# Sharing the last low parts of attention between GpSimd and VectorE, copying the context's low parts on ScalarE, and adding fillers on TensorE, in a decoder layer on 8 cores

## The chip, the cores and the metric

The kernel runs on all 8 cores of one Trainium2 chip. Each core computes one half (256 rows) of one of the four sequences and shares nothing with the others. The metric is device time in microseconds of the slowest core. A core has five engines with a queue each: TensorE (PE, matrix products into PSUM; PEld are its weight loads), VectorE (DVE), ScalarE (ACT), GpSimd (POOL) and SyncE (SP, which issues DMAs here). An engine works its queue in order, and engines wait for each other through semaphores.

## The reference

```python
x = x + self_attention(layernorm(x))     # 32 heads, 8 key/value groups, 8-bit activations, ternary weights, RoPE, no mask
x = x + cross_attention(layernorm(x), context)   # 64 context tokens, masked
x = x + expert(layernorm(x))             # 8 experts of rank 16, the top one per token

def _bitlinear(x, w):                    # Wq, Wk, Wv, Wo of the self attention
    return jnp.einsum('...i,oi->...o', _act_quant(x), _weight_quant(w))

def _act_quant(x):                       # one scale per token: 127 / its largest magnitude
    scale = QB / jnp.clip(jnp.max(jnp.abs(x), axis=-1, keepdims=True), 1e-05, None)
    return jnp.clip(jnp.round(x * scale), -QB - 1, QB) / scale

scores = einsum('bgrqd,bgkd->bgrqk', q, k) / sqrt(32);  attn = softmax(scores)
out = einsum('bgrqk,bgkd->bgrqd', attn, v);  return _bitlinear(out, Wo)
```

x is 4 x 512 x 1024, the context 4 x 64 x 1024, all in fp32. The output projection of the self attention quantises each token by its largest magnitude over all heads, so it can't start before the last pair of heads is done.

## The kernel before

There are two blocks, and all engines meet between them. **`project`** normalises the tokens, quantises them and the weights, and computes keys, values and queries. **`attend_and_finish`** does the rest.

**The steps of attention.** Heads are taken in pairs (16 pairs, `h`), two pairs to a key/value group; a step is one pair and one chunk `c` of 128 keys, 64 steps in all (`STEPS`). In a step TensorE computes the scores of the chunk (L1080), 128 x 512 (two heads of 256 rows), into one of two banks; ScalarE takes the exponential into `pt` (L1385). The exponential is used as a bf16 high part, read in place, and an fp16 low part, `lo = pt - high`, which VectorE (L1638) or GpSimd (L1562) computes: `low_of(h)` says which chunks of a pair fall to which. Two pairs later TensorE multiplies both parts with the values (`weigh`, L1094 to L1096), a quarter of the queries per step, and VectorE divides by the sum (`divide`, L1644 and L1646) into `att`. `weigh` of a pair waits for all its low parts and for the division two pairs back (`o_free`).

Beside it, in the same steps: the score maxima of later pairs (TensorE L1052, VectorE L1634), which are turned and laid down as a row (TensorE L1059, ScalarE L1374) and copied by DMA to where the scores of the next group use them, so steps 8, 16, ... 56 wait for such a DMA; pieces of the later weights, which are scaled on ScalarE (L1390, L1403), cut on VectorE (L1652, L1658) and rounded to fp16 on GpSimd (L1569), a piece every fourth step; and, in steps 23 to 46 (`CTX_AT`, `CTX_STEPS`), the products of the context with its key and value weights (L1109, L1111).

**The context's parts.** ScalarE copies those products to SBUF in step 48 (L1493) and makes the high half in step 49 (L1496); GpSimd makes the low half in step 53 (L1576, `CTX_LOW_AT`). Each half is then laid out by 18 small copies (`context_parts`): 16 of 32 partitions x 128 elements for the keys, two of 64 x 256 for the values. The low ones are GpSimd's (`context_low`, L1550), two a step from step 54 on, the high ones ScalarE's (`context_high`, L1411), after the steps. The cross attention needs all 36.

**The end of attention.** Before, `LOW_ALONE` is 13: all low parts of pairs 13 to 15 are VectorE's, and GpSimd's wait in step 53 is for the last of its own. VectorE reduces the largest magnitude per token of the first 12 pairs in step 59 (`oam2`, L1786), and after the last division that of the last four (`oam`, L1796); from the two come the token scales (`o_scale`, L1800). Then the tokens are scaled (L1804), turned (L1153), laid out by ScalarE (`lay_out`, L1421), projected with `Wo` (L1168), added and normalised; the normalised tokens are turned and laid out again (`lay_z`, L1428), multiplied with the query weights (L1142, `queries`, L1437), and the cross attention follows.

**Fillers.** `keep_warm` issues products whose result nobody reads (L107). In `project` 24 follow the first turn of the queries (`cos_done` 1) and 12 the last (`cos_done` 4). In the attention `HEAD_FILLS` gives those ahead of step 0, and `fills_at(step)` those in each `weigh`: none in steps 23 to 46, one where maxima are computed in the same step, two from step 50 on. `weigh` starts with pair 2's step 8; steps 0 to 7 have none.

The order on each engine is written out by hand, as the loops over `step` show.

## Time and profile before

| | us |
|---|---|
| median of the 3 runs shown | 281.83 (275.23 to 283.44) |
| the profiled execution | 276.69 |
| its span (core 2, the slowest) | 274.6 |
| the other cores | 269.3 to 273.0 |

| core 2 | busy us | share of the span |
|---|---|---|
| PE | 220.4 | 80% |
| VectorE | 211.3 | 77% |
| ScalarE | 156.2 | 57% |
| GpSimd | 139.1 | 51% |

The span runs from the first to the last instruction of a core; the program's time is that of the slowest core with what lies around its span. Busy shares are means over stages that differ: they say which engine to look at, and the rows of a stage say what it waits for. The chain that ended last runs through PE for 34% of the span and through VectorE for 29%.

### The profile page before, as it was taken

The numbers are of one execution on the slowest core, as the hardware profiler recorded it, in microseconds if no ns is written. First come the engines' busy times: TensorE is split into PE (matmuls) and PEld (weight loads), VectorE is DVE, ScalarE is ACT, GpSimd is POOL, SyncE is SP. The second block draws the span as 40 slices with busy tenths as digits, with TensorE's granted clock in tenths as the row PEclk, the third lists the DMA queues.
The fourth block names the chain that finished last, engine by engine and source line by source line (L and its number), as shares of the span: only waits on it lengthen the run. The fifth ranks groups of instructions, "written<-read, shape, count | busy, mean of one in ns | idle before, by whom it ended". The sixth has DMA issues, their size and how long they took to land.

```text
span 274.6 us, 5529 instructions; the slowest of 8 cores (269.3 to 274.6 us)
## 1 busy us (share of the span) xinstructions
PE 220.4 (80%) x2178; PEld 142.3 (52%) x2178; DVE 211.3 (77%) x402; ACT 156.2 (57%) x250; POOL 139.1 (51%) x164
## 2 busy tenths in 40 slices
PE   5501279996967688899998978789989999979984
PEld 2101266442422245676775646545979975734651
DVE  0749984799789999986899989795896744691774
ACT  0395673954447899945896785544827644340210
POOL 0002894787502274974688688613298749011030
PEclk9999999997999979975999999799999999998999
DMA  5999999000089631222224339382000000000004
GB/s 108 311 341 296 316 319 310 20 0 0 0 243 231 232 101 47 80 79 77 79 79 126 107 86 322 132 271 113 4 2 2 0 2 2 0 0 2 0 0 154
DMA packets 11612, 31.55 MB, mean 115 GB/s; under 512 B 4162, under 2 KB 4546, under 8 KB 10948
## 3 DMA queue, kind: packets, MB, share of 16 engines
q1 hardware_dynamic: 11008, 31.07, 36.4%
q8 instruction: 17, 0.28, 0.5%
q10 hardware_dynamic: 580, 0.14, 0.2%
q14 instruction: 7, 0.06, 0.1%
HBM read 30.14 MB, written 1.05 MB: 114 GB/s over the span
## 4 chain that ended last, share of the span: by engine, by line
PE 34%; DVE 29%; ACT 6%; issue 2%; DMA 1%; SPq 0%; DVEq 0%
PE a_psO L1142 8%; DVE a_nm L1634 8%; DVE a_lo L1638 7%; PE a_psM L1142 4%; PE a_psM L1168 3%; PE a_psM L1052 2%; PE a_psS L1080 2%; DVE a_raw L1658 2%; PE a_psC L1142 2%; DMA a_st<-a_ms 1%; PE a_psC L1109 1%; DVE a_pt L1687 1%; DVE wq_lo L1652 1%; DVE wq_late_lo L1667 1%; PE a_psS L1153 1%
## 5 line engine op out<-in xcount | busy, mean ns | idle before, releaser
L1562 POOL TENSOR_TENSOR a_lo<-a_pt 128x512 f16<-128x512 f32 x34 | 39.5, 1173 | 29.7 <-ACT a_pt L1385 29.6
L1385 ACT ACTIVATE a_pt<-a_psS 128x512 f32<-128x512 f32 x64 | 36.7, 587 | 15.1 <-PE a_psS L1080 14.8
L1634 DVE TENSOR_REDUCE a_nm<-a_psM 128x1 f16<-128x512 f32 x60 | 39.8, 685 | 5.8 <-PE a_psM L1052 5.5
L1080 PE MATMUL a_psS<-a_st 97*128 97x512 f16 x64 | 26.1, 407 | 4.7 <-ACT a_pt L1385 3.0
L1094 PE MATMUL a_psO<-heads,a_pt 128*128 128x33 f16 x256 | 26.3, 183 | 2.0 <-DVE xt L1646 2.0
L1638 DVE TENSOR_TENSOR a_lo<-a_pt 128x512 f16<-128x512 f32 x30 | 26.7, 908 | 0.0
L1052 PE MATMUL a_psM<-a_st 96*128 96x512 f16 x60 | 24.0, 412 | 3.3 <-DVE a_nm L1634 3.0
L1094 PEld LDWEIGHTS a_psO<-heads,a_pt 128*128 128x128 bf16 x256 | 22.6, 100 | 7.4 <-issue 3.7
L1096 PE MATMUL a_psO<-heads,a_lo 128*128 128x33 f16 x256 | 25.9, 181 | 0.0
L1095 PE MATMUL a_psO<-heads,a_pt 128*128 128x32 f16 x256 | 25.9, 180 | 0.0
L1095 PEld LDWEIGHTS a_psO<-heads,a_pt 128*128 128x128 bf16 x256 | 21.6, 100 | 4.9 <-issue 1.4
L1096 PEld LDWEIGHTS a_psO<-heads,a_lo 128*128 128x128 f16 x256 | 21.2, 98 | 0.0
L1695 DVE TENSOR_TENSOR a_st<-a_psS,a_st 128x512 f16<-128x512 f32 (+1 forms) x16 | 8.8, 552 | 14.3 <-ACT a_st L1428 14.3
L1428 ACT ACTIVATE a_st<-a_psS 128x512 f16<-128x512 f32 (+1 forms) x16 | 7.8, 490 | 20.8 <-PE a_psS L1234 16.4
L1591 POOL TENSOR_TENSOR va<-va,seed 128x1 f32<-128x1 f32 x4 | 0.8, 188 | 32.0 <-DVE seed L1681 32.0
L1369 ACT ACTIVATE a_st<-a_psT 96x1024 f16<-96x1024 f16 (+1 forms) x16 | 12.7, 795 | 7.2 <-PE a_psT L1043 7.2
L496 POOL TENSOR_SCALAR p_raw_v<-p_raw_v,wr 128x2048 f32<-128x2048 f32 x1 | 2.0, 1976 | 24.7 <-DVE wr L609 24.7
L107 PE MATMUL a_psO<-heads,id 128*128 128x380 f16 x46 | 13.1, 333 | 1.5 <-DVE xt L1646 1.5
L1569 POOL TENSOR_SCALAR Wo<-a_raw 128x1024 f16<-128x1024 f32 x8 | 9.5, 1183 | 5.6 <-DVE a_raw L1658 5.5
L316 PE MATMUL p_psT<-id,p_y 128*128 128x128 f32 x32 | 6.0, 349 | 7.6 <-POOL p_y L492 5.5
L1142 PE MATMUL a_psO<-a_zT_hi,wq_late_hi 128*128 128x128 f16 x64 | 10.9, 219 | 1.0 <-DVE a_lo L1710 1.0
L107 PE MATMUL p_psT<-p_Wt 128*128 128x512 f16 x36 | 9.6, 436 | 2.4 <-DVE p_turn_s L631 2.4
(307 smaller groups left out, 706.7 us busy)
## 6 DMA issues: line engine op xcount, KB each, us to landing
p_raw_q<-wqT SPq DMA_DIRECT2D x8, 512.0 KB, 23.0
a_raw<-woT SPq DMA_DIRECT2D x8, 512.0 KB, 3.6
xt<-x SPq DMA_DIRECT2D x4, 512.0 KB, 8.6
Wo<-wo_nat SPq DMA_DIRECT2D x4, 512.0 KB, 22.6
a_raw<-wq SPq DMA_DIRECT2D x4, 512.0 KB, 6.7
a_pt<-wout SPq DMA_DIRECT2D x4, 512.0 KB, 7.1
a_raw<-wout SPq DMA_DIRECT2D x3, 512.0 KB, 8.4
p_nat_k<-wk_nat SPq DMA_DIRECT2D x1, 1024.0 KB, 13.2
```

The source lines that it names most:

```text
L107: pe.matmul(bank, lhs, rhs, start=True, stop=True)
L1052: pe.matmul(bank[:], st[0:96, g % ST_RING, 1 + pr, t * P:(t + 1) * P], st[0:96, g % ST_RING, 0, :], start=True, stop=True).then_inc(m_full, 1)
L1080: pe.matmul(psS[step % 2][:], st[0:97, g % ST_RING, 0, c * P:(c + 1) * P], st[0:97, g % ST_RING, 1 + pr, :], start=True, stop=True).then_i ...
L1094: pe.matmul(bank[:, t, :], pt_hi[h % 3][:, c, q], Vs[:, c, g, 0:DH + 1], start=(c == 0), stop=False)
L1095: pe.matmul(bank[:, t, 0:DH], pt_hi[h % 3][:, c, q], Vs[:, c, g, DH + 1:], start=False, stop=False)
L1096: mm = pe.matmul(bank[:, t, :], lo[:, h % 3, c, q], Vs[:, c, g, 0:DH + 1], start=False, stop=(c == NT - 1))
L1142: mm = pe.matmul(bank, l, r, start=(first and i == 0), stop=(last and i == len(terms) - 1))
L1369: act.activation(st[0:96, g % ST_RING, first:first + num, :].rearrange("p a q -> p (a q)"), psT[0:96, 0:num * S], ACT.Copy).then_inc(t_fre ...
L1385: act.activation(pt[:, h % 3, c, :], psS[step % 2][:], ACT.Exp).then_inc(s_free, 1)
L1562: ins = pool.tensor_tensor(lo[:, h % 3, c, :], pt[:, h % 3, c, :], pt_hi[h % 3][:, c, :], ALU.subtract)
L1634: dve.tensor_reduce(nm[:, g % 2, t, pr:pr + 1], bank_of(w)[0][:], AX.X, ALU.max, negate=True).then_inc(m_free, 1)
L1638: ins = dve.tensor_tensor(lo[:, h % 3, c, :], pt[:, h % 3, c, :], pt_hi[h % 3][:, c, :], ALU.subtract)
```

## The change

- `project`: 16 fillers into another bank start as soon as the values are read (`kv_free`), then 16 instead of 24 behind the first turn, 12 as before behind the last.
- Attention: `HEAD_FILLS` gives three more; steps 0 to 7 get one filler each; `fills_at` returns 0 only in steps 39 to 46, so steps 23 to 38 get one each.
- `low_of`: pairs 13 and 14 give chunks 1 and 3 to GpSimd, pair 15 chunk 1; pair 12 gives three chunks to GpSimd instead of two.
- The context's low copies go from GpSimd to ScalarE, two behind the exponential of each step from 54 to 62. Their source is still made by GpSimd in step 53, without its wait for its earlier low parts; behind it in the queue stand the later low parts.
- 14 instead of 4 of the context's high copies stand ahead of the first `lay_out`, and the other four ahead of `lay_z`.
- The first reduce of the token maxima takes 8 pairs in step 46 instead of 12 in step 59, so the last takes 8 instead of 4.

```diff
-WARM_PROJECT = (24, 12)
+WARM_PROJECT = (16, 12)
-HEAD_FILLS = (0, 4, 2, 2)
+HEAD_FILLS = (0, 4, 3, 4)
...
+            pe.wait_ge(kv_free, NT)
+            keep_warm(pe, WARM_PROJECT[0], psA[:, 1], Wt[:, 0, 0:P], Wt[:, 0, 0:S])
             pe.wait_ge(cos_done, 1)
             keep_warm(pe, WARM_PROJECT[0], psT[0][:], Wt[:, 0, 0:P], Wt[:, 0, 0:S])
...
 def fills_at(step):
-    if CTX_AT <= step < CTX_AT + CTX_STEPS:
+    if CTX_AT + CTX_STEPS * 2 // 3 <= step < CTX_AT + CTX_STEPS:
         return 0
     return 1 if rows_at(step) else 2
...
-EARLY_PAIRS = HP - 4
+EARLY_PAIRS, EARLY_AT = HP - 8, STEPS - 18
...
-def dve_chunks(h):
-    return 2 if h % 2 == 1 and h < HP * KC // (2 * KC - 2) or h == HP - 4 else 1
 def low_of(h):
-    n = NT if h >= LOW_ALONE else dve_chunks(h)
-    return tuple(range(n)), tuple(range(n, NT))
+    if h == HP - 1:
+        pool = (1,)
+    elif h >= LOW_ALONE:
+        pool = (1, 3)
+    else:
+        pool = (2, 3) if h % 2 == 1 and h < HP * KC // (2 * KC - 2) else (1, 2, 3)
+    return tuple(c for c in range(NT) if c not in pool), pool
...
                     pe.wait_ge(lo_dve, h + 1)
-                    pe.wait_ge(lo_pool, min(h + 1, LOW_ALONE))
+                    pe.wait_ge(lo_pool, h + 1)
...
+                if h < 2:
+                    fill(1)
                 if h >= 2:
                     weigh(h - 2, c, fills=fills_at(step))
...
+            def context_low(first, last):
+                act.wait_ge(ctx_split, 3)
+                act.wait_ge(zeroed, 7)
+                for _, (src, dst) in context_parts[first:last]:
+                    act.activation(dst, src, ACT.Copy).then_inc(ctx_lo, 1)
...
+                if step > CTX_LOW_AT:
+                    first = CTX_LOW_STEP * (step - CTX_LOW_AT - 1)
+                    context_low(first, min(first + CTX_LOW_STEP, len(context_parts)))
                 if step == CTX_OUT:
...
             late_high(1)
-            context_high(0, 4)
+            context_high(0, 14)
             lay_out(0)
             late_high(2)
             lay_out(1)
             late_high(3)
-            context_high(4, 8)
+            context_high(14, len(context_parts))
             lay_z("ln", 0)
-            context_high(8, len(context_parts))
             queries(0, 0)
...
                 if step == CTX_LOW_AT:
-                    pool.wait_ge(lo_pool, LOW_ALONE)
                     pool.wait_ge(ctx_split, 2)
                     pool.tensor_tensor(flat[1][:], ctx_kv[:], flat[0][:], ALU.subtract).then_inc(ctx_split, 1)
-                    pool.wait_ge(ctx_split, 3)
-                if step > CTX_LOW_AT:
-                    first = CTX_LOW_STEP * (step - CTX_LOW_AT - 1)
-                    for j in range(first, min(first + CTX_LOW_STEP, len(context_parts))):
-                        context_low(j)
...
-                if 1 <= h <= LOW_ALONE and c < dve_chunks(h - 1):
+                if 1 <= h <= LOW_ALONE and c in low_of(h - 1)[0]:
                     low(h - 1, c)
-                if step > NT * LOW_ALONE:
+                if step > NT * LOW_ALONE and (step - 1) % NT in low_of((step - 1) // NT)[0]:
                     low(*divmod(step - 1, NT))
...
-                if step == STEPS - 5:
+                if step == EARLY_AT:
                     dve.wait_ge(o_free, EARLY_PAIRS)
```

## Rows read from the trace of the kernel before

**Rows 1.** The cores: span, mean granted clock of TensorE.
```profile
core 2: 274.6 us, clock 0.956
core 4: 273.0 us, clock 0.944
```
**Rows 2.** Stretches of core 2 (steps 0-7, 23-30, 52-63): length, each engine's busy time, clock, DMA.
```profile
74.20:95.00 20.80, 14.12 (x96) 6.26 (x96) 19.30 (x40) 13.58 (x22) 4.42 (x4) 1.00 0.80 229
118.90:132.50 13.60, 13.45 (x153) 9.27 (x149) 10.24 (x22) 7.99 (x14) 6.95 (x8) 0.62 0.25 78
158.90:172.50 13.60, 10.80 (x186) 7.33 (x182) 12.38 (x18) 9.27 (x16) 12.07 (x18) 1.00 0.72 233
```
**Rows 3.** The same view of core 4: steps 23 to 30, steps 31 to 38.
```profile
120.80:130.60 9.80, 9.80 (x150) 7.17 (x147) 9.01 (x20) 7.24 (x14) 6.43 (x7) 0.90 0.39 109
130.70:139.80 9.10, 9.10 (x146) 6.82 (x145) 8.73 (x17) 8.41 (x14) 7.30 (x8) 1.00 0.42 119
```
**Rows 4.** Timeline of core 2, end of `project`: start, length, instruction [idle before, releaser].
```profile
64.25 9.63 PE L107 MATMUL p_psT<-p_Wt 128*128 128x512 f16 x36 [2.37 <-DVE p_turn_s L631]
69.33 0.47 DVE L631 SCALAR_TENSOR_TENSOR p_turn_s<-p_psA,p_sx_q,p_sn 128x256 f32<-128x256 f32 x1
70.69 2.00 DVE L713 TENSOR_TENSOR heads<-p_turn_c,heads 128x512 f16<-128x512 f32 x2
74.21 0.06 DVE L1628 MEMSET a_magic<- 128x1 f32 x1 [1.52 <-PEq L150]
```
**Rows 5.** Timeline of core 2, TensorE: a product of 512 columns, a filler, the next.
```profile
154.82 0.38 PE L1052 MATMUL a_psM<-a_st 96*128 96x512 f16 x1
155.04 0.32 PE L107 MATMUL a_psO<-heads,id 128*128 128x380 f16 x1
155.20 0.18 PE L1094 MATMUL a_psO<-heads,a_pt 128*128 128x33 f16 x1
```
**Rows 6.** Timeline of core 2, ScalarE, from step 52 to the first queries.
```profile
159.99 1.65 ACT L1385 ACTIVATE a_pt<-a_psS 128x512 f32<-128x512 f32 x3
...
162.38 1.23 ACT L1403 ACTIVATE a_raw<-a_raw,a_magic,wr 128x1024 f32<-128x1024 f32 x1
...
171.88 0.60 ACT L1385 ACTIVATE a_pt<-a_psS 128x512 f32<-128x512 f32 x1 [0.25 <-PE a_psS L1080]
...
181.05 0.60 ACT L1421 ACTIVATE a_lo<-a_psS 128x512 f16<-128x512 f32 x1 [5.50 <-PE a_psS L1153]
...
192.44 2.62 ACT L1411 ACTIVATE kB_hi<-a_ctx_hi 32x128 f16<-32x128 f16 x8
195.08 0.87 ACT L1411 ACTIVATE vB_hi<-a_ctx_hi 64x256 f16<-64x256 f16 x2
```
**Rows 7.** Timeline of core 2, GpSimd, steps 50 to 53.
```profile
158.38 2.47 POOL L1562 TENSOR_TENSOR a_lo<-a_pt 128x512 f16<-128x512 f32 x2
161.49 1.42 POOL L1569 TENSOR_SCALAR Wo<-a_raw 128x1024 f16<-128x1024 f32 x1 [0.64 <-DVE a_raw L1658]
162.88 1.34 POOL L1576 TENSOR_TENSOR a_ctx_lo<-ctx_kv,a_ctx_hi 128x384 f16<-128x384 f32 x1
```
**Rows 8.** Timeline of core 2, VectorE: low parts, one maximum, the two token reduces.
```profile
122.37 0.68 DVE L1638 TENSOR_TENSOR a_lo<-a_pt 128x512 f16<-128x512 f32 x1
...
155.24 0.69 DVE L1634 TENSOR_REDUCE a_nm<-a_psM 128x1 f16<-128x512 f32 x1 [0.44 <-PE a_psM L1052]
...
161.32 3.44 DVE L1638 TENSOR_TENSOR a_lo<-a_pt 128x512 f16<-128x512 f32 x3
...
169.94 1.74 DVE L1786 TENSOR_REDUCE a_oam<-xt 128x2 f32<-128x1536 f32 x1
...
174.00 1.41 DVE L1638 TENSOR_TENSOR a_lo<-a_pt 128x512 f16<-128x512 f32 x2
...
178.10 0.69 DVE L1796 TENSOR_REDUCE a_oam<-xt 128x2 f32<-128x512 f32 x1
```
**Rows 9.** Timeline of core 2, TensorE: the last product of the first queries.
```profile
195.49 0.22 PE L1142 MATMUL a_psO<-a_zT_hi,wq_lo 128*128 128x128 f16 x1
```

More of the change, by code:

```diff
@@ L1546, in clear_context @@
                 pool.wait_ge(zeroed, 7)
-            def context_low(i):
-                _, (src, dst) = context_parts[i]
-                pool.tensor_copy(dst, src).then_inc(ctx_lo, 1)
-                pool.wait_ge(ctx_lo, i + 1)
             ch = Chain(pool, pool_links)
@@ L1570, in _ @@
                                            ALU.add).then_inc(done[i % RAW_RING], 1)
-                        if step > CTX_LOW_AT:
-                            pool.wait_ge(done[i % RAW_RING], i // RAW_RING + 1)
                 if step == CTX_LOW_AT:
-                    pool.wait_ge(lo_pool, LOW_ALONE)
                     pool.wait_ge(ctx_split, 2)
                     pool.tensor_tensor(flat[1][:], ctx_kv[:], flat[0][:], ALU.subtract).then_inc(ctx_split, 1)
-                    pool.wait_ge(ctx_split, 3)
-                if step > CTX_LOW_AT:
-                    first = CTX_LOW_STEP * (step - CTX_LOW_AT - 1)
-                    for j in range(first, min(first + CTX_LOW_STEP, len(context_parts))):
-                        context_low(j)
             pool.wait_ge(o_scale, 1)
```

## The prediction

> **What bounds the kernel now.** First the spans of the cores: the program ends with its slowest core, core 2 at 274.6 us, and core 4 stands at 273.0 [rows 1]. The profiled execution took 276.69 us, so 2.1 us lie around the span. Then core 2 by stage [rows 2]: in no stage is one engine the bound throughout. In attention steps 0 to 7 VectorE is busy 19.3 of 20.8 us, TensorE 14.1. Steps 23 to 30 took 13.6 us there, at a mean clock of 0.62, that is partly at 1.2 GHz; core 4 needed 9.8 us for them, and 9.10 for steps 31 to 38 at full clock, with TensorE busy all of it [rows 3]. From step 52 on VectorE is the busiest, 12.4 of 13.6 us. So each edit is costed in its own stage.
>
> **The end of the projection.** TensorE starts its 36 fillers at 64.25, 2.37 us after its last product, and is done at 73.88; VectorE's last work ends at 72.69, and its first instruction of the next block waits for TensorE's queue [rows 4]. So the fillers end the block. A product of 512 columns holds TensorE 0.22 us at full clock (154.82 to 155.04 in [rows 5]); 36 of them are 7.9 us, and these took 9.63, so some ran at 1.2 GHz, behind the idle 2.37. After the change 16 fillers start behind that last product on `kv_free`, at about 61.9; they and the next 16 take 7.0 us, to 68.9. The last 12 still wait for the fourth turn, at 69.80 [rows 4], and end at 72.5. Then VectorE at 72.69 ends the block: 1.2 us gained, on every core. Bounds: 1.5 (everything that the wait shows) and 0 (the clock falls all the same). I take **-1.2**.
>
> **More fillers at the head.** Three more before the first maxima and eight in steps 0 to 7, 0.22 us each, go where TensorE is idle 6.7 us in 20.8 and VectorE isn't [rows 2]: **0**. Were that cover gone, 11 x 0.22 = 2.4 us.
>
> **Fillers in steps 23 to 38.** One filler of 380 columns per step, which holds TensorE 0.16 us (its start to the next product's) [rows 5]. In steps 31 to 38 TensorE has no idle time [rows 3], so 8 x 0.16 = 1.3 us is added in full. In steps 23 to 30 core 4 has none either, but its clock of 0.90 says that a part ran at 1.2 GHz, which more products may end sooner: I take 0.9 of 1.3. Sum for a core like core 4: **+2.2** (bounds +2.6 and 0). Core 2 has more to win: if its 13.6 us become 9.8, it gets 3.8 back and pays 2.6, **-1.2**; if the clock stays low, each of the eight fillers there costs twice as much, 2.6 + 1.3 = +3.9.
>
> **Token maxima early.** The reduce of 2 x 768 elements took 1.74 us and the last one of 2 x 256 took 0.69 [rows 8]; that is 1.05 us per 1,024 elements, so 2 x 512 take 1.2 us. One such leaves step 59 and one comes in at step 46, where VectorE idles 0.44 us for TensorE ahead of a maximum [rows 8]: steps 47 to 51 run some 0.7 us late. At the very end 1.2 replaces 0.69 on the path: +0.5.
>
> **The end of attention, steps 49 to 63.** Before, VectorE sets the pace: its low parts take 1.15 us each there (3.44 for three), against 0.68 where one stands alone [rows 8]. Six of its 14 low parts go (one of pair 12, two each of 13 and 14, one of 15), and 1.74 us of reduce. That side is relieved by some 6 x 0.9 + 1.7 = 7 us and is not the bound any more. What it is handed to is:
>
> - *GpSimd.* It gets low part 1 of pair 12 in step 49 and part 1 of pair 13 in step 53, and both stand in its queue ahead of the split of the context (L1576). Before, its two low parts of pair 12 end at 160.85, the rounding runs 161.49 to 162.91, the split 162.88 to 164.22 [rows 7]. After: pair 12 ends at about 161.6 (1.04 to 1.24 later, less an idle gap; the 0.7 us from step 46 falls into it), then pair 13 (its exponential ends at 161.7) to 162.9, rounding 1.3 to 164.2, split 1.34: 165.5.
> - *ScalarE.* Its exponentials of steps 52 to 54 start at 159.99 [rows 6] and now at 160.7, the last ending at 162.3. Then, in step 54, it waits for that split: **3.2 us of stall**, with all later exponentials queued behind it, and TensorE's scores behind those (two banks). Bounds 2.6 (GpSimd at 1.04 each) and 4. Then the 18 copies: 8 of the high copies took 2.62 us, 0.327 each, and two of the wide ones 0.87 [rows 6]; the low ones have the same shape, so 16 x 0.327 + 0.87 = 6.1 us. Beside them 9 exponentials at a pitch of 0.5 (three in 1.65) and one scaling of 1.1 (1.23 less overlap) [rows 6]. 165.5 + 6.1 + 4.5 + 1.1 = 177.2, and 177.4 at the end of the last one.
> - *The last low part* (VectorE, 0.69) then ends at 178.1; before, at 175.41 [rows 8]. +2.7, and with the longer last reduce **+3.2**. What follows the last low part (the last pair's products, its division) is as before. If ScalarE stalled not at all, 177.4 would be 174.2, and the sum of this stage 0; if TensorE came out of the 3 us wait at 1.2 GHz, about +1 more.
>
> **Context high copies.** Ten of them stand between `lay_z` and the first queries, 192.44 to 195.95 [rows 6], and the chain of waits runs through them. They look worth 3.5 us. But the products that those queries read end at 195.71 [rows 9], and ScalarE is free for them at 195.95: **-0.2**. Their new place is covered: before the first layout of the output ScalarE is idle 5.50 us [rows 6]; ten more copies take 3.3. That cover is thin, since ScalarE comes 4.9 us later out of the steps (its exponentials ended at 172.48 [rows 6]) and the layout only 3.2 later: 5.5 - 1.7 - 3.3 = 0.5 us left.
>
> **The sum.** Core 2: -1.2 + 0 - 1.2 + 3.2 - 0.2 = +0.6. A core without a long stretch at 1.2 GHz to win back, core 4: -1.2 + 2.2 + 3.2 - 0.2 = +4.0, 273.0 to 277.0; it becomes the slowest, and with the 2.1 us around it gives **279.0 us**, +0.8% on 276.69. The runs shown go from 275.23 to 283.44 with a median of 281.83, 5.1 over the profiled one; the forecast is on the profiled one's footing, and the upper end of the range allows for such a spread.
>
> **A rule against the change.** A low part that takes 0.68 us alone took 1.15 while GpSimd rounded and split [rows 7, 8]: the two engines don't run side by side there. The Trainium skill ("SBUF — State Buffer", section "Who interferes with whom") says why: a VectorE instruction with two inputs in SBUF and a GpSimd instruction that reads SBUF exclude each other, the later one waiting for the whole of the earlier. By that rule sharing low parts between the two buys no parallel time. My sum already has GpSimd at 1.2 to 1.3 an instruction.
>
> **Rivals.**
> 1. *The context steps stay at 1.2 GHz* (ends slower). Place: steps 23 to 30. For it: the clock of 0.62 there with TensorE busy 13.45 of 13.6 us [rows 2], so being busy did not bring it back. Against: core 4 came out of it sooner [rows 3], and the fillers are wide. Core 2 then: 276.69 - 1.2 + 3.9 + 3.2 - 0.2 = 282.4. It decides if the low clock lasts through four or more steps. Chance 0.18.
> 2. *ScalarE is not held* (the split comes before step 54's exponential ends, or VectorE's relief carries through): the stage gives 0 instead of +3.2, 275.8; with full clock in the context steps too (core 4's 9.8 us become 9.1) 275.1. Against: GpSimd's queue, where every entry ahead of the split has a row. Chance 0.20.
> 3. *The two engines exclude each other fully* (the rule above). Between steps 52 and 54 VectorE has two low parts and a clip, 0.6 each: 1.8 us into GpSimd's queue, of which about 0.7 is in my durations. The split is 1.1 later, and the time 280.1. Chance 0.07.
> 4. *The high copies were the path after all*, so that the whole 3.5 us comes back: 275.7. Against: rows 9. Chance 0.05.
>
> The forecast has 0.50. Faster by over 2% (about what a measurement of this kernel can tell from no change; under 271.2) needs rivals 2 and 4 together and the clock as well: 0.06. Slower by over 2% (above 282.2) takes half of rival 1, a fifth of the forecast's own spread (the clock at the end of attention, a slower core) and a little of 3: 0.22. Within: 0.72. Range: 273.5 (rival 2, less 1 us for the clock) to 285 (rival 1 with the spread of the runs).
>
> **What would show it.** The next block starts 1.2 us earlier. ScalarE shows an idle gap of about 3 us in step 54, ended by GpSimd's split, and then copies between all exponentials, one step per 1.15 us. GpSimd's split ends some 1.3 us later against step 52. From the first exponential of step 52 to the token scale (L1800), 19.7 us before, takes about 23. Steps 31 to 38 take 10.4 instead of 9.1 us. The last reduce takes 1.2 us. The forecast is wrong if that gap is under 1 us, if steps 31 to 38 don't lengthen, or if the queries come 3 us earlier against the token scale.

## The result and the profile after

The changed kernel took 277.28 us in the median of 20 runs, the kernel before 277.08 in 20 runs beside it. The ratio is 1.0056, with a 95% interval of 1.0033 to 1.0079: 0.6% slower, less than the 2% that counts as a difference, but clear of the noise. Ratios leave out executions in which one half of the chip's cores ran at a lower clock, which a median over all runs holds, so the two can differ. The median of 281.83 us that was shown ahead of the prediction rested on three runs; 277.08 rests on twenty.

The profiled execution took 277.36 us. Its cores, against [rows 1]:

```profile
core 1: 275.5 us, clock 0.962
core 2: 273.5 us, clock 0.961
core 4: 274.3 us, clock 0.961
```

Over all eight cores the spans went from 269.3 to 274.6 before to 271.9 to 275.5: the mean core lost 2.6 us (271.0 to 273.6), the slowest only 0.9. So the change also narrowed the spread: between the slowest and the fastest core lie 3.6 us in the mean of the executions compared, and 5 to 7 us in those of the kernel before that the experiments were timed against.

Core 2 by stage, columns as in [rows 2]: steps 0 to 7, 23 to 30, 31 to 38, 39 to 46, 52 to 63.

```profile
70.25:91.05 20.80, 15.96 (x106) 7.15 (x106) 19.08 (x40) 13.58 (x22) 4.42 (x4) 1.00 0.73 229
115.50:128.70 13.20, 13.20 (x158) 9.06 (x155) 9.72 (x19) 7.95 (x14) 7.31 (x8) 0.74 0.28 81
128.70:139.00 10.30, 10.30 (x154) 7.60 (x154) 9.42 (x17) 8.56 (x14) 7.50 (x8) 1.00 0.37 103
139.00:149.60 10.60, 10.60 (x135) 7.16 (x135) 8.74 (x18) 7.48 (x12) 8.79 (x9) 1.00 0.36 102
156.30:174.90 18.60, 13.39 (x213) 8.75 (x211) 8.80 (x14) 13.75 (x32) 11.01 (x10) 0.82 0.62 198
```

The last stretch is the loss: 18.6 us where it was 13.6 [rows 2]. ScalarE is now its busiest engine with 13.75 us, VectorE fell from 12.38 to 8.80, and neither fills the stretch. Steps 31 to 38 took 10.3 instead of 9.10 us [rows 3], but steps 39 to 46 took 10.6, with TensorE busy throughout. In the kernel before they took longer, on core 4:

```profile
139.80:151.60 11.80, 10.83 (x135) 7.10 (x135) 10.87 (x19) 7.89 (x12) 9.52 (x10) 1.00 0.32 91
```

The end of the projection on core 2 after, timeline, against [rows 4]: the idle 2.37 us ahead of the fillers is gone, and the block ends with the rotation.

```profile
58.91 3.61 PE L107 MATMUL p_psA<-p_Wt 128*128 128x512 f16 x16
62.36 3.62 PE L107 MATMUL p_psT<-p_Wt 128*128 128x512 f16 x16
67.08 2.76 PE L107 MATMUL p_psT<-p_Wt 128*128 128x512 f16 x12 [1.10 <-DVE p_turn_s L633]
67.91 2.00 DVE L715 TENSOR_TENSOR heads<-p_turn_c,heads 128x512 f16<-128x512 f32 x2
70.25 0.06 DVE L1627 MEMSET a_magic<- 128x1 f32 x1 [0.34 <-PEq L150]
```

The waits of core 2 after, from 155 to 180 us: engine, line, the releaser, total, times, longest. ScalarE's first low copy waits 4.2 us for GpSimd's split, and through the exponentials queued behind it TensorE's scores (L1082) and VectorE's clip (L1657) wait as well.

```profile
DVE a_raw L1657 <- ACT a_raw L1407: 4.6, 2, 4.2
...
ACT kB_lo L1421 <- POOL a_ctx_lo L1580: 4.2, 1, 4.2
PE a_psS L1082 <- ACT a_pt L1389: 4.1, 2, 3.1
```

The same stretch in the timeline (GpSimd, ScalarE, VectorE), against [rows 6 to 8]:

```profile
155.46 4.36 POOL L1569 TENSOR_TENSOR a_lo<-a_pt 128x512 f16<-128x512 f32 x3
159.79 1.48 POOL L1576 TENSOR_SCALAR Wo<-a_raw 128x1024 f16<-128x1024 f32 x1
161.24 0.90 POOL L1580 TENSOR_TENSOR a_ctx_lo<-ctx_kv,a_ctx_hi 128x384 f16<-128x384 f32 x1
...
156.28 1.65 ACT L1389 ACTIVATE a_pt<-a_psS 128x512 f32<-128x512 f32 x3
162.18 0.64 ACT L1421 ACTIVATE kB_lo<-a_ctx_lo 32x128 f16<-32x128 f16 x2 [4.24 <-POOL a_ctx_lo L1580]
162.72 0.57 ACT L1389 ACTIVATE a_pt<-a_psS 128x512 f32<-128x512 f32 x1
...
167.01 0.64 ACT L1421 ACTIVATE kB_lo<-a_ctx_lo 32x128 f16<-32x128 f16 x2
...
168.29 0.64 ACT L1421 ACTIVATE kB_lo<-a_ctx_lo 32x128 f16<-32x128 f16 x2
...
178.21 1.22 DVE L1795 TENSOR_REDUCE a_oam<-xt 128x2 f32<-128x1024 f32 x1
...
180.13 0.23 DVE L1799 TENSOR_SCALAR a_osq<-a_osq,cst 128x2 f32<-128x2 f32 x1
```

Three low parts on GpSimd took 1.45 us each, then came the round, then the split. After the wait every step costs one pair of copies and one exponential in turn (167.01 to 168.29), 1.28 us. The best single measure of the end of attention is **from the start of step 52's first exponential to the end of the token scale** (L1800 before, L1799 here): 156.28 to 180.36, 24.1 us. It is 24.05 to 24.11 on all eight cores, and 19.57 to 19.74 before (20.52 on core 4). This stretch is called *the tail* below. On core 2 before it runs from 159.99 [rows 6] to the end of this line:

```profile
179.49 0.23 DVE L1800 TENSOR_SCALAR a_osq<-a_osq,cst 128x2 f32<-128x2 f32 x1
```

### The profile page after: what moved, and what is told of

The parts are those of the page before. It is cut to its first block, busy times and chain, and to the rows that moved or that the text cites. A ratio compares the mean times of both kernels' runs of the same rounds, so it can differ in the third digit from the quotient of the medians.

```text
span 275.5 us, 5606 instructions; the slowest of 8 cores (271.9 to 275.5 us)
## 1 busy us (share of the span) xinstructions
PE 223.4 (81%) x2213; PEld 144.6 (52%) x2213; DVE 206.0 (75%) x396; ACT 162.1 (59%) x268; POOL 135.8 (49%) x152
## 3 DMA queue, kind: packets, MB, share of 16 engines
HBM read 30.14 MB, written 1.05 MB: 113 GB/s over the span
## 4 chain that ended last, share of the span: by engine, by line
PE 43%; DVE 15%; ACT 8%; POOL 3%; issue 3%; ACTq 0%; DVEq 0%
PE a_psO L1144 9%; PE a_psM L1144 4%; DVE a_nm L1633 4%; PE a_psM L1054 3%; PE a_psM L1170 3%; PE a_psS L1082 3%; ACT a_pt L1389 3%; POOL a_lo L1569 2%; PE a_psC L1111 2%; PE a_psC L1144 2%; PE a_psC L107 2%; PE a_psC L1113 2%; PE a_psO L107 2%; PE a_psS L1155 1%; ACT kB_lo L1421 1%
## 5 line engine op out<-in xcount | busy, mean ns | idle before, releaser
L1569 POOL TENSOR_TENSOR a_lo<-a_pt 128x512 f16<-128x512 f32 x40 | 46.3, 1169 | 37.5 <-ACT a_pt L1389 37.3
L1389 ACT ACTIVATE a_pt<-a_psS 128x512 f32<-128x512 f32 x64 | 37.0, 588 | 10.9 <-PE a_psS L1082 10.6
L1082 PE MATMUL a_psS<-a_st 97*128 97x512 f16 x64 | 26.4, 412 | 7.2 <-ACT a_pt L1389 7.2
L1637 DVE TENSOR_TENSOR a_lo<-a_pt 128x512 f16<-128x512 f32 x24 | 21.4, 890 | 5.4 <-ACT a_pt L1389 5.4
L1054 PE MATMUL a_psM<-a_st 96*128 96x512 f16 x60 | 22.9, 394 | 2.0 <-DVE a_nm L1633 1.5
L107 PE MATMUL a_psO<-heads,id 128*128 128x380 f16 x62 | 20.5, 370 | 0.5 <-DVE xt L1645 0.5
L1082 PEld LDWEIGHTS a_psS<-a_st 97*128 97x128 f16 x64 | 7.4, 116 | 9.5 <-ACT a_pt L1389 8.7
L1462 ACT ACTIVATE a_junk<-a_junk,a_exp_scale 128x512 f32<-128x512 f32 x8 | 5.8, 722 | 8.7 <-DVE a_junk L1717 8.7
## 6 DMA issues: line engine op xcount, KB each, us to landing
p_raw_q<-wqT SPq DMA_DIRECT2D x8, 512.0 KB, 22.2
```

Source lines behind the costliest of these rows:

```text
L107: pe.matmul(bank, lhs, rhs, start=True, stop=True)
L1054: pe.matmul(bank[:], st[0:96, g % ST_RING, 1 + pr, t * P:(t + 1) * P], st[0:96, g % ST_RING, 0, :], start=True, stop=True).then_inc(m_full, 1)
L1082: pe.matmul(psS[step % 2][:], st[0:97, g % ST_RING, 0, c * P:(c + 1) * P], st[0:97, g % ST_RING, 1 + pr, :], start=True, stop=True).then_i ...
L1389: act.activation(pt[:, h % 3, c, :], psS[step % 2][:], ACT.Exp).then_inc(s_free, 1)
L1569: ins = pool.tensor_tensor(lo[:, h % 3, c, :], pt[:, h % 3, c, :], pt_hi[h % 3][:, c, :], ALU.subtract)
L1637: ins = dve.tensor_tensor(lo[:, h % 3, c, :], pt[:, h % 3, c, :], pt_hi[h % 3][:, c, :], ALU.subtract)
```

## The experiments

Theory: the tail is late because ScalarE is held behind GpSimd's split, whose place in GpSimd's queue is behind the newly shared low parts; the fillers cost little or nothing in the end. Rivals: the fillers of steps 23 to 38 cost it; the copies on ScalarE cost it by themselves; sharing low parts buys no time. Each run is timed against the kernel before, on the same chip.

**1. The split moved ahead.** In the changed kernel, GpSimd's loop:

```diff
+                if step == CTX_SPLIT_AT:      # 50
+                    pool.wait_ge(ctx_split, 2)
+                    pool.tensor_tensor(flat[1][:], ctx_kv[:], flat[0][:], ALU.subtract).then_inc(ctx_split, 1)
                 if c in low_of(h)[1]:
...
-                if step == CTX_LOW_AT:        # 53
-                    pool.wait_ge(ctx_split, 2)
-                    pool.tensor_tensor(flat[1][:], ctx_kv[:], flat[0][:], ALU.subtract).then_inc(ctx_split, 1)
```

> The changed kernel with one instruction moved: GpSimd's split of the context's low part is put at step 50, ahead of its share of the last low parts, instead of at step 53 behind them. Theory (ScalarE is held in step 54 by that split, 4.24 us in the changed kernel's trace, and everything behind it is late by what it waits): the wait goes and some 3 to 4.2 us with it, so 273.1 to 274.3 us against 277.3, about 3 us under the kernel before; ScalarE keeps its 1.28 us a step. Rival 'the copies on ScalarE set the pace themselves': the wait goes but returns as waits of later exps on the last low parts, which GpSimd now starts some 0.9 us later; under 1.5 us is gained, 276 us or more. Rival 'the fillers cost it': no gain, 277.

Measured: 274.04 us, ratio 0.9884 (0.9844 to 0.9924). One instruction moved turns +0.6% into -1.2%. The timeline of core 3:

```profile
157.94 1.35 POOL L1570 TENSOR_TENSOR a_ctx_lo<-ctx_kv,a_ctx_hi 128x384 f16<-128x384 f32 x1
159.24 4.38 POOL L1573 TENSOR_TENSOR a_lo<-a_pt 128x512 f16<-128x512 f32 x3
...
158.77 1.65 ACT L1390 ACTIVATE a_pt<-a_psS 128x512 f32<-128x512 f32 x3
160.31 0.62 ACT L1422 ACTIVATE kB_lo<-a_ctx_lo 32x128 f16<-32x128 f16 x2
...
178.23 0.23 DVE L1800 TENSOR_SCALAR a_osq<-a_osq,cst 128x2 f32<-128x2 f32 x1
```

The copies follow the exponentials without a gap, and the tail is 158.77 to 178.46, 19.69 us: 4.4 less, more than the wait alone, and still only what the kernel before had. The theory holds; the rival that the wait would return elsewhere falls.

**2. The end of attention alone**, in the kernel before:

```diff
-    return 2 if h % 2 == 1 and h < HP * KC // (2 * KC - 2) or h == HP - 4 else 1
+    if h == HP - 1:
+        pool = (1,)
+    elif h >= LOW_ALONE:
+        pool = (1, 3)
...
+                    context_low(first, min(first + CTX_LOW_STEP, len(context_parts)))   # on ScalarE
...
-                        context_low(j)                                                 # on GpSimd
```

> The kernel before with the end-of-attention part alone: the last low parts split between GpSimd and VectorE and the context's low copies on ScalarE; fillers, token maxima and high copies as before. Theory (step 52 to the token scale grew from 19.72 to 24.07 us, 4.35, by this part): 3 to 4.4 us slower than the kernel before, 280 to 281.5 us against 277.1. Rival 'the early token maxima and the thin cover of the high copies make a good part of that': 1 to 2 us slower, 278 to 279. Rival 'the fillers of steps 23 to 38 cost it': no change, 277.

Measured: 280.51 us, ratio 1.0063 (1.0004 to 1.0122). The waits of core 4:

```profile
ACT kB_lo L1417 <- POOL a_ctx_lo L1577: 4.2, 1, 4.2
```

The wait is the same 4.2 us, and the tail is 23.5 to 23.7 us, +3.8. In the executions compared, the mean core went from 271.2 to 274.7 us, +3.5; the time, which is the slowest core's, rose by 0.1 to 3.4 us (the interval of the ratio). So this part makes a loss by itself; the interval is too wide to weigh it closer by time.

**3. The fillers of steps 23 to 38 alone**, in the kernel before:

```diff
-    if CTX_AT <= step < CTX_AT + CTX_STEPS:
+    if CTX_AT + CTX_STEPS * 2 // 3 <= step < CTX_AT + CTX_STEPS:
         return 0
```

> The kernel before with the second filler a step in steps 23 to 38 alone. Prediction on record: steps 31 to 38 become 1.3 us longer and nothing gives it back, so 1 to 2.2 us slower on cores whose clock was high in that stretch, 278 to 279 us. Theory formed since (VectorE falls behind in 31 to 38 and sets the pace in 39 to 46, so a slower TensorE in the first stretch only spares it the wait in the second): steps 31 to 38 +1.2, steps 39 to 46 -1.2, and what is left is steps 23 to 30 (+0.6 where the clock was high, -3 where it was low, as on cores 2 and 7 before): within 0.7 us of 277.1. Rival 'they are what makes the changed kernel slower': 1.5 us or more slower.

Measured: 276.28 us, ratio 0.9961 (0.9926 to 0.9995). Steps 23 to 30, 31 to 38 and 39 to 46 of core 4:

```profile
117.80:128.90 11.10, 11.10 (x158) 7.98 (x155) 8.98 (x17) 7.71 (x14) 6.99 (x8) 0.91 0.25 87
128.90:139.30 10.40, 10.40 (x155) 7.70 (x155) 9.51 (x18) 8.67 (x14) 7.61 (x8) 1.00 0.36 104
139.30:149.70 10.40, 10.40 (x134) 7.06 (x132) 8.60 (x17) 7.40 (x12) 8.70 (x9) 1.00 0.35 103
```

Steps 31 to 38 pay the 1.3 us in full and steps 39 to 46 give 1.4 back, against 9.10 and 11.80 before. In 39 to 46 VectorE had been busy 10.87 us of 11.80, 8.60 now. Some of its work moved into the steps ahead, as the theory says: nine of the score maxima fall into the stage instead of ten. But more than half of what it no longer needs there is shorter instructions: two clips at 0.68 us instead of 1.10 and two low parts at 0.84 instead of 1.05. The rival that these fillers make the kernel slower falls. What puts them on the winning side is the slowest core: in the executions compared the mean core rose from 271.2 to 271.9 us, the slowest fell from 275.3 to 274.3, and in this profile no core took more than 11.1 us for steps 23 to 30. That the fillers keep the clock up there is not shown: cores 2 and 4 of the changed kernel, which has them, took 13.2.

**4. The projection's fillers alone**, in the kernel before:

```diff
-WARM_PROJECT = (24, 12)
+WARM_PROJECT = (16, 12)
...
+            pe.wait_ge(kv_free, NT)
+            keep_warm(pe, WARM_PROJECT[0], psA[:, 1], Wt[:, 0, 0:P], Wt[:, 0, 0:S])
             pe.wait_ge(cos_done, 1)
```

> The kernel before with the change of the projection's fillers alone: 16 of them ahead of the rotation's wait and 16 behind it instead of 24 behind it. Theory: the block's start 1.2 us earlier (12.4 to 11.3 us measured in the changed kernel from the end of the key and value projection), and all of it stays in the end: 275.9 us against 277.1. Rival 'the gain is lost to whatever comes later (the mean of the cores, the clock of the first steps)': under 0.4 us, 276.7 to 277.1.

Measured: 276.24 us, ratio 0.9924 (0.9867 to 0.998), with the block's start 1.15 us earlier as forecast. It brought a second gain that was not forecast. Core 4 before in steps 0 to 7, then core 4 here:

```profile
76.00:96.70 20.70, 16.86 (x87) 7.21 (x87) 17.99 (x38) 13.31 (x22) 3.22 (x4) 0.75 0.81 230
```

```profile
73.60:93.00 19.40, 13.01 (x86) 5.59 (x85) 18.10 (x38) 13.13 (x22) 3.17 (x4) 1.00 0.76 238
```

Four cores before ran a part of these steps at 1.2 GHz and took 17.2 to 17.4 us from the first exponential of step 0 to that of step 8, the others 16.3; here all eight took 16.3. Before, TensorE had been idle for 2.37 us ahead of the project's fillers [rows 4], and the granted clock fell behind that gap (0.68 on core 4 from 65 to 70 us); here it stays at 1.00. Between that fall and the one in steps 0 to 7 core 4 was back at 1.00 (70 to 80 us), and the eighth experiment holds the clock with the gap still there, so that the gap alone decides is not shown.

**5. The end of attention undone**, all the rest of the change kept (the diff of 2 backwards).

> The changed kernel with its end-of-attention part undone (low parts and the context's low copies as in the kernel before), all the rest kept: both fillers, early token maxima, high copies. Theory (the end-of-attention part alone costs, 24.07 us from step 52 to the token scale against 19.72; the rest gains about 1.2 at the projection and 1.1 in the first steps): 273 to 274.5 us, like the kernel with the split moved early (274.0), 1.0 to 1.7% under the kernel before. Rival 'the fillers of steps 23 to 38 or the early token maxima cost a part of the slowdown too': 275.5 to 277. If it comes out clearly under the kernel with the early split, the copies on ScalarE cost even without their wait.

Measured: 274.81 us, ratio 0.9898 (0.9847 to 0.9949), with a tail of 18.5 to 20.0 us. So what lies outside the end of attention is worth 1.0%, and the change lost all of that and 0.6% more at one place. The end thus costs 1.6% on top of the rest, where the second experiment had 0.6% (0.0 to 1.2) for it alone; by the mean core the two are nearer, +4.2 us (269.2 to 273.4) and +3.5.

**6. The low copies late on GpSimd.** The first experiment's kernel, with ScalarE's copies taken out and GpSimd's put behind its last low part:

```diff
-                if step > CTX_LOW_AT:          # ScalarE
-                    context_low(first, min(first + CTX_LOW_STEP, len(context_parts)))
...
+            pool.wait_ge(lo_pool, HP)          # GpSimd, behind the steps
+            for j in range(LOW_BEFORE_Y):       # 5
+                context_low(j)
             pool.wait_ge(o_scale, 1)
             pool.tensor_scalar(y[:, 1, :], att[:, 1, :], osq[:, 1:2], MAGIC, ALU.mult, ALU.add).then_inc(y_pool, 1)
+            pool.wait_ge(y_pool, 1)
+            for j in range(LOW_BEFORE_Y, len(context_parts)):
+                context_low(j)
```

> The changed kernel with the split at step 50 and the context's 18 low copies back on GpSimd, but behind its last low part: 5 there and 13 behind its half of the rounded output. ScalarE then has exps alone, some 0.60 us each instead of 1.28 with the copies. Theory 'ScalarE is the pace once its wait is gone': the exps of steps 55 to 63 are done some 3 to 5 us sooner than with the early split, but VectorE and GpSimd cannot take the low parts that fast: GpSimd's two of a pair are 2 x 1.4 us, so a pair takes some 3 us and not 5.1, and 1.5 to 4 us come off, 270 to 272.5 us. Rival 'low parts on two engines at once are as slow as on VectorE alone (1.46 and 1.17 us side by side, 1.14 and 0.68 alone)': 0 to 1.5 us, 272.5 to 274. Rival 'the copies now collide with VectorE behind the token scale': the token scale comes earlier but the queries' first step does not: 274 or more.

Measured: 271.48 us, ratio 0.9798 (0.9767 to 0.983): **2.0% faster than the kernel before (1.7 to 2.3), the best of all**, with a tail of 17.75 to 17.84 us on every core. Against the 19.69 of the first experiment that is 1.9 us: so much did the copies on ScalarE cost even without their wait, and to that extent the rival 'the copies cost it by themselves' holds. Core 3 from step 52 to GpSimd's last low part, with columns as in [rows 2], and its GpSimd timeline:

```profile
155.50:169.20 13.70, 11.04 (x214) 7.96 (x213) 12.58 (x18) 10.53 (x19) 13.58 (x10) 1.00 0.86 236
```

```profile
156.03 4.38 POOL L1569 TENSOR_TENSOR a_lo<-a_pt 128x512 f16<-128x512 f32 x3
...
161.83 2.91 POOL L1569 TENSOR_TENSOR a_lo<-a_pt 128x512 f16<-128x512 f32 x2
...
169.22 1.67 POOL L1554 COPY kB_lo<-a_ctx_lo 32x128 f16<-32x128 f16 x5
173.52 1.34 POOL L1584 TENSOR_SCALAR a_pt<-xt,a_osq 128x1024 f32<-128x1024 f32 x1 [2.63 <-DVE a_osq L1803]
174.92 5.83 POOL L1554 COPY kB_lo<-a_ctx_lo 32x128 f16<-32x128 f16 x11
```

GpSimd is busy 13.58 us of 13.70 and VectorE 12.58; ScalarE no longer sets the pace, and its last exponential ends 11.2 us behind step 52's first instead of 18.6. The rest of the copies lies behind GpSimd's half of the rounded output, where the queries' first step came no later (16.0 us behind the token scale, as on core 2 of the changed kernel).

**7. Without the fillers of steps 23 to 38**: the first experiment's kernel with the diff of 3 backwards.

> The kernel with the early split without the second filler in steps 23 to 38. Theory (VectorE's backlog takes back what the fillers cost in 31 to 38, and steps 23 to 30 are paid by the clock): the cores' mean is 0.5 to 1.5 us shorter, and the slowest core as it was within 1 us, 273 to 275 us. Rival 'the fillers keep the clock up and so the slowest core': 1 us or more slower than with them, 275 or more. Rival 'they cost their time in full': 271.5 to 272.5.

Measured: 277.27 us, ratio 0.9891 (0.9818 to 0.9965). With these fillers the ratio was 0.9884 (0.9844 to 0.9924), so it tells nothing apart; 11 asks again.

**8. The fillers of the head alone**, in the kernel before:

```diff
-HEAD_FILLS = (0, 4, 2, 2)
+HEAD_FILLS = (0, 4, 3, 4)
...
+                if h < 2:
+                    fill(1)
```

> The kernel before with the fillers of the block's head and of steps 0 to 7 alone. The prediction on record put them at nothing. In the changed kernel steps 0 to 7 take 16.3 us on every core, before 17.2 to 17.4 on the four cores at half clock from 83 to 95 us. Theory (the projection's fillers did that: with them alone all eight cores have 16.3): here the half clock and the 17.3 us stay on some cores, no change, within 0.7 us of 277. Rival 'these fillers hold the clock too': 16.3 on all cores, about 1 us faster.

Measured: 277.44 us, ratio 1.0002 (0.9964 to 1.004). Core 4, steps 0 to 7 and 8 to 15:

```profile
74.10:93.60 19.50, 14.96 (x98) 6.69 (x96) 17.99 (x38) 13.24 (x22) 3.29 (x4) 1.00 0.85 237
93.60:106.70 13.10, 10.63 (x138) 6.76 (x137) 13.04 (x19) 12.20 (x23) 6.62 (x6) 0.87 0.25 80
```

The time is as theory had it, its reason is not: here too steps 0 to 7 run at full clock and take 16.3 us on all eight cores, as the rival said, although the clock fell behind the gap of 2.37 us as before (0.83 on core 4 from 60 to 70 us). But steps 8 to 15 took 12.5 us on average instead of 11.9, and nothing is left of it. That my 0 for the head came out is luck: two effects cancel of which I had neither, and in the whole change the projection's fillers were enough for the clock of steps 0 to 7 by themselves.

**9. The sharing undone**: the sixth experiment's kernel ("the run before last but two" in the text below) with the low parts of the last three pairs all on VectorE, and pair 12's as before.

```diff
-    elif h >= LOW_ALONE:
-        pool = (1, 3)
+    n = NT if h >= LOW_ALONE else dve_chunks(h)
+    return tuple(range(n)), tuple(range(n, NT))
```

> The kernel of the run before last but two (split at step 50, the context's low copies late on GpSimd) with the low parts shared as in the kernel before: all of the last three pairs on VectorE alone. This asks what the sharing itself is worth. With it four low parts take some 2.9 us on two engines (GpSimd 1.46 each, VectorE 1.1 to 1.5 each), alone on VectorE four take 2.7 us (0.68 each) if GpSimd is quiet. Theory 'sharing buys nothing, the two engines slow each other': step 52 to the token scale within 0.8 us of the shared one's 17.8, 270.7 to 272.3 us against 271.5. Rival 'sharing is a real gain': 2 us or more longer, 273.5 or more, since VectorE then has 12 low parts instead of 8 in that stretch. Rival 'they exclude each other fully, and the shared ones pay for it': 1 us or more faster, 270.5 or less.

Measured: 273.97 us, ratio 0.9899 (0.9858 to 0.994), with a tail of 18.5 to 20.0 us. The sharing is worth about 1%, as the rival 'a real gain' has it; my theory that it buys nothing falls. Core 6, from step 52 on, and its timeline on VectorE and GpSimd:

```profile
155.30:169.00 13.70, 10.33 (x201) 7.42 (x200) 13.48 (x22) 8.80 (x15) 7.92 (x9) 1.00 0.76 269
```

```profile
156.51 3.57 DVE L1641 TENSOR_TENSOR a_lo<-a_pt 128x512 f16<-128x512 f32 x3
...
164.67 2.78 DVE L1641 TENSOR_TENSOR a_lo<-a_pt 128x512 f16<-128x512 f32 x4
...
157.46 1.48 POOL L1576 TENSOR_SCALAR Wo<-a_raw 128x1024 f16<-128x1024 f32 x1
163.75 3.16 POOL L1554 COPY kB_lo<-a_ctx_lo 32x128 f16<-32x128 f16 x5
```

VectorE alone is the bound here, 13.48 us of 13.70. Its low parts took 1.19 us each where GpSimd had wide instructions for most of the time and 0.69 beside its narrow copies. I had counted four parts at 0.68 against four shared ones in 2.9 us, but VectorE's divisions and clips come on top of its own parts, while GpSimd's share runs beside those.

**10. Token maxima and high copies alone**, in the kernel before:

```diff
-EARLY_PAIRS = HP - 4
+EARLY_PAIRS, EARLY_AT = HP - 8, STEPS - 18
...
-            context_high(0, 4)
+            context_high(0, 14)
```

> The kernel before with the early token maxima of eight pairs and the regrouped high copies alone. Prediction on record: steps 47 to 51 0.7 us later, the last reduction 0.5 us longer, the queries' first step 0.2 earlier. Theory formed since (the reduction of 1.74 us that stood between the last low parts leaves VectorE's path, and 1.2 instead of 0.7 comes back at the end): step 52 to the token scale 0.5 to 1.2 us shorter, steps 47 to 51 0.2 to 0.7 longer, the queries 0.2 earlier: -1 to +0.3 us, 276 to 277.4. Rival 'on record': +0.7 to +1.2, 277.8 to 278.3.

Measured: 280.51 us, ratio 0.9979 (0.9934 to 1.0025). Steps 48 to 51 took 4.67 instead of 4.48 us, and the tail is 18.8 to 20.0, in the mean 19.3 for 19.8 before. No loss: the theory formed since fits, the +1.2 on record does not.

**11. The sixth kernel without the fillers of steps 23 to 38.**

> The fastest kernel so far (271.5 us: split at step 50, the context's low copies late on GpSimd) without the second filler in steps 23 to 38. The look at the same edit with the copies on ScalarE was spread too wide to tell (ratio to the kernel before 0.982 to 0.997). Theory (steps 23 to 47 take 31.55 us with the fillers and 30.5 without where the clock stays high, but 34.1 without where it falls, against 33.6 with): the cores' mean 0.3 to 1 us shorter, the slowest core the same within 1 us, 270.5 to 272.5 us. Rival 'the fillers keep the slowest core's clock': 1 us or more slower, 272.5 or more. Rival 'they cost their time': 270.3 or less.

Measured: 274.09 us, ratio 0.9868 (0.98 to 0.9936) against 0.9798 with them. Core 4, steps 23 to 30, and the same core of the sixth kernel:

```profile
115.90:129.50 13.60, 13.45 (x152) 9.39 (x149) 10.38 (x22) 8.04 (x14) 6.99 (x8) 0.62 0.28 80
```

```profile
118.20:128.90 10.70, 10.55 (x161) 7.67 (x158) 10.12 (x23) 8.04 (x14) 7.44 (x8) 1.00 0.36 101
```

Where the clock falls in this stretch, the steps take 13.6 us without the fillers; where it holds, 9.5 (core 5: 118.85 to 128.30). With them it is 13.2 and 10.6. Followed on, from the exponential of step 23 to that of step 47, it takes 29.8 to 30.8 us without them and 31.4 to 31.5 with them where the clock holds, 33.9 to 34.5 and 34.0 to 34.3 where it falls, and it fell on three cores in either profile. So the fillers cost the other cores about a microsecond there and hardly change the slow ones. The ratios point to the fillers, by 0.7%, but their intervals overlap, and the two cases of the clock change by core from run to run; what the fillers are worth, and by what, stays open.

**12. The copies on ScalarE alone**, in the kernel before: the diff of 2 without its low parts.

> The kernel before with the context's low copies on ScalarE alone; the low parts of the last three pairs stay on VectorE, and GpSimd has only its rounded piece ahead of the split (1.42 and 1.34 us from 157.7 in the kernel before). Theory (the wait came of the two halves of the change together: the shared low parts stand in GpSimd's queue ahead of the split that the copies wait for): ScalarE waits 0.5 to 1.5 us instead of 4.2, then goes at 1.28 us a step, and its last exp ends some 172.5 on the clock of the profile of before, as late as there on core 2; step 52 to the token scale 19.7 to 21 us against 23.5 with both halves: 277 to 278.4 us. Rival 'the copies on ScalarE cost by themselves': 22 us or more from step 52 to the token scale, 279 or more. Rival 'a gain by itself, GpSimd being quiet beside VectorE's low parts': under 19 us, 276.3 or less.

Measured: 281.59 us, with 281.34 beside it for the kernel before; no ratio came of this run, so the trace alone speaks. The waits of core 4 and its GpSimd timeline:

```profile
ACT kB_lo L1417 <- POOL a_ctx_lo L1578: 2.6, 1, 2.6
```

```profile
154.36 2.47 POOL L1566 TENSOR_TENSOR a_lo<-a_pt 128x512 f16<-128x512 f32 x2
157.47 1.42 POOL L1573 TENSOR_SCALAR Wo<-a_raw 128x1024 f16<-128x1024 f32 x1 [0.64 <-DVE a_raw L1655]
158.86 1.34 POOL L1578 TENSOR_TENSOR a_ctx_lo<-ctx_kv,a_ctx_hi 128x384 f16<-128x384 f32 x1
```

The wait is 2.6 us, not the 0.5 to 1.5 of my theory, and the tail 21.9 us, outside the theory's 19.7 to 21 and just under the rival's 22. So the theory ahead of the experiments is right on the wait, but only in part on where it came from. Three fifths of the wait were there without any shared low part: the split already stood late in the queue, and it harmed nobody as long as its readers stood behind it on the same engine. The move of the copies made 2.2 of the tail's 3.8 us (19.7 to 21.9), the sharing on top of it 1.6 (to 23.5).

## Why the prediction was right and where it was wrong

- **The mechanism and its place: right.** The idle gap of ScalarE in step 54, ended by the split, copies between all exponentials, and the chain behind it stand in the trace as forecast; undoing that one wait gives 1.7% (ratios 1.0056 and 0.9884).
- **Its size: the term of +3.2 was mis-sized, +4.35 was measured** (19.72 to 24.07 on core 2). From step 52's first exponential the sum gives 22.2 us, not the "about 23" named beside it, because it lets that step begin 0.7 us late. Against 22.2 the split ended 1.06 us later, 5.86 for 4.8: GpSimd's low parts and round were costed at 1.04 to 1.3 us from rows where VectorE left it alone for part of the time, and took 1.45 and 1.48, while the split itself took 0.90 for 1.34. So the wait was 4.24 instead of 3.2, outside my bounds of 2.6 to 4. From there to the end of the last exponential it took 12.77 us for 11.9: the turn was 1.28 us, not 1.15, since 0.5 for an exponential came from three overlapping ones [rows 6], while beside a copy each takes its 0.60. What follows was right, 5.44 us to the token scale for 5.5.
- **The projection: right**, 1.15 us for 1.2. Its effect on the clock of steps 0 to 7 was missed: I had looked at core 2 alone there, at 1.00 [rows 2], and core 4 had 0.75.
- **Fillers in steps 23 to 38: wrong step.** The 1.3 us in steps 31 to 38 came (10.3 for 9.10), and I let it stand as a loss. The stage behind it was 11.80 us long, with VectorE and TensorE busy for 10.87 and 10.83 of it and waiting for each other in the rest, and took it back: over steps 23 to 46 core 5, which lost the full clock for under 4 us before and not at all after, went from 30.58 to 31.45 us, +0.9 for the +2.2 of the sum. What a slower engine costs in one stage has to be followed into the next one that waits for another engine. Rival 1 fell too: the clock was low for a part of steps 23 to 30 on three cores, on core 2 for some three steps of the four that it asks for, and they took 13.2 us at the most, where it had 13.6 + 2.6.
- **Token maxima: mis-sized**, 0.2 us late instead of 0.7; the last reduce took 1.22 as computed, and 1.74 us of reduce between the low parts went.
- **High copies: right.** Not 3.5 us but 0.24 came of them (6.27 to 6.03 from the end of the centring to the queries' first copy), and the thin cover held: ScalarE idled 0.38 us ahead of the first layout, for 0.5 computed.
- **The rule against sharing**, 280.1 us in rival 3, where full exclusion was put into the GpSimd queue: the split ended 5.86 us behind step 52's first exponential, 4.23 before; +1.6, between the +1.3 that I had named as the forecast's sign and that rival's +2.4. In the ninth run, VectorE's low parts went from 0.69 to 1.19 us beside GpSimd's wide instructions, and back to 0.69 beside its narrow copies. That much speaks for the Trainium skill ("SBUF — State Buffer", section "Who interferes with whom"), by which a VectorE instruction with two inputs in SBUF and a GpSimd instruction that reads SBUF exclude each other. But with both engines at it, a low part on each took some 1.46 us for the two (sixth run), where alone they take 1.04 and 0.68; so some 0.26 of 1.72 overlapped, and sharing them still paid 1%.
- **The number: the step that failed is its footing.** The sum was made on the profiled execution of 276.69 us, and there it said +0.8% where +0.6% was measured. But 279.0 us lies 1.0% *under* the 281.83 that stood as the median. I noted that gap, left it to the upper end of the range, and so forecast a time that reads as faster than the median shown while arguing for slower; slower is what was measured. Over twenty runs the median was 277.08, close to the profiled execution: three runs from 275.23 to 283.44 were too few to forecast against, and the text should have given its forecast as a difference, and said of which number.
- **That +0.8% lies so close to +0.6% is luck in part.** In the two profiled executions, with the mean over the eight cores where they differ, the terms came out at -1.15 for the projection (-1.2 forecast), -0.5 for steps 0 to 7 (0), +0.8 for steps 23 to 46 (+2.2), +4.3 for the tail and +0.2 ahead of it (+3.2 together) and, on core 2, -0.24 for the high copies (-0.2): +3.4 for the +4.0 of core 4, with an end costed too low and fillers too high. And the slowest core, which makes the time, rose by only 0.9 us.
- **The choice of the slowest core** was the other weak step: 277.0 us for core 4, which came to 274.3. The last product of the key and value projection ends 57.9 to 63.3 us after a core's first instruction in the profiles here, whatever the kernel. These 5.4 us are more than the whole sum, and core 4 had 61.8 before and 59.3 after.

## What to carry to other kernels

When the readers of a value move to another engine, look up where its producer stands in its own queue: a place that cost nothing while producer and reader shared an engine can become a wait as long as everything ahead of it. Here the same change was 0.6% slower or 1.2% faster by the place of one instruction, and 2% faster once the copies went behind the last work that others wait for. Follow a loss into the next stage before it is counted, and compare a forecast as a difference against the execution that it was summed on.

## What the runs showed of the hardware

- VectorE and GpSimd, each on wide instructions over the same memory, slow each other: low parts of 128 x 512 at 0.68 and 1.04 us alone, 1.1 to 1.5 and 1.46 side by side. GpSimd's narrow copies (32 x 128) left VectorE's low parts at 0.69 and took 0.63 themselves instead of 0.33 (3.16 for five beside four low parts, 1.67 for five without).
- Ahead of the attention TensorE was idle for 2.37 us in the kernel before, and the granted clock fell behind the gap. In the five profiles with that gap and no fillers in steps 0 to 7 (before, 2, 3, 10, 12) four to seven cores of eight took 16.7 to 17.4 us for those steps, with the clock low again in a part of them. In the nine with fillers in the gap, in the steps (8) or in both, all took 16.3. Why some cores fell and others did not stays open.
